# An expert-layer kernel on one core: third layer and transposes of z change places on TensorE

## What was changed

In TensorE's loop `transpose_z(i)` moves behind `third_layer(i - 1, ...)`. The waits for the last two low tiles of W3 move from turn 0 to turn 1, where the first third layer stands. No other engine's instructions change place.

```diff
                 if i + 3 < NB:
                     transpose_x(i + 3)
-                transpose_z(i)
-                if i == 0:
+                if i == 1:
                     low_made(pe, W_TILES - 3)
                     low_made(pe, W_TILES - 1)
                 if i:
                     third_layer(i - 1, of[i - 1])
+                transpose_z(i)
             third_layer(NB - 1, of[NB - 1])
```

## The computation

```python
def _expert_mlp(x, W1, b1, W2, b2, W3, b3):
    h = gelu(einsum('bnd,dh->bnh', x, W1) + b1)      # 128 -> 512
    h = gelu(einsum('bnh,hk->bnk', h, W2) + b2)      # 512 -> 512
    return einsum('bnh,hd->bnd', h, W3) + b3         # 512 -> 128

scores = einsum('bnd,ed->bne', x, expert_tokens)
_, topk_idx = top_k(scores, 2)
for i in range(8):
    w = mean((topk_idx == i), axis=-1, keepdims=True)
    outputs = outputs + _expert_mlp(x, W1[i], b1[i], ...) * w
```

## Baseline

| what | us |
|---|---|
| median of three runs | 419.63 (418.81 to 421.4) |
| span of the profiled execution | 431.4 |
| TensorE busy, matmuls | 311.5 |
| VectorE busy | 271.2 |
| ScalarE busy | 183.2 |
| GpSimd busy | 163.2 |
| L1115, second layer, 276 matmuls | 64.7 busy |

### Its profile

How to read it: one execution, slowest core, us unless ns; L and a number is a source line. 1 busy time by engine, 2 the same in 40 slices (tenths; PEclk the granted TensorE clock), 3 DMA queues, 4 the chain that set the end, 5 groups by cost and what they waited for, 6 DMA issues and landing times.

```text
span 431.4 us, 7928 instructions
## 1 busy us (share of the span) xinstructions
PE 311.5 (72%) x2495; PEld 190.2 (44%) x2495; DVE 271.2 (63%) x709; ACT 183.2 (42%) x406; POOL 163.2 (38%) x185
## 2 busy tenths in 40 slices
PE   1757599999876748544999999999925275786820
PEld 1553244444343213343566666666515243564710
DVE  3587768888857233569777677767665854544513
ACT  7340147766434663402444454455382206335602
POOL 8203004134311999768055222322330472054560
PEclk9966989999998858655999999999985775696975
DMA  5689913434110456411356111010002013111114
GB/s 191 230 211 277 403 72 92 138 92 140 52 49 5 153 186 196 140 44 57 97 183 210 33 33 26 27 32 21 14 21 97 25 50 84 36 47 37 32 40 147
DMA packets 23237, 43.31 MB, mean 100 GB/s; under 512 B 3661, under 2 KB 13612, under 8 KB 23070
## 3 DMA queue, kind: packets, MB, share of 16 engines
q0 software_dynamic: 8336, 26.47, 18.9%
q1 hardware_dynamic: 13758, 13.64, 11.8%
q10 hardware_dynamic: 1104, 2.70, 1.8%
HBM read 27.25 MB, written 15.30 MB: 99 GB/s over the span
## 4 chain that ended last, share of the span: by engine, by line
PE 51%; DVE 20%; issue 8%; DMA 7%; POOL 5%; ACT 5%; another core or an unknown queue 1%; SPq 1%; ACTq 1%; POOLq 0%; DVEq 0%
PE pair L1115 14%; PE bank L1239 4%; PE bank L1012 4%; PE bank L1125 3%; PE bank L1136 3%; PE pair L970 3%; PE pair L1103 3%; DVE mA L1427 3%; PE bank L990 3%; POOL w_sb L663 2%; DMA back<-y_rows 2%; PE pair L1227 2%; POOL y_rows L733 2%; DMA y_rows<-y_sb,id_now 2%; PE bank L1004 2%
## 5 line engine op out<-in xcount | busy, mean ns | idle before, releaser
L1115 PE MATMUL pair<-w_sb,h 128*128 x276 | 64.7, 385 | 6.2 <-DVE h L1550 6.2
L1427 DVE TENSOR_REDUCE mA<-pair 128x2 f32<-128x256 f32 (+3 forms) x64 | 50.8, 821 | 16.6 <-PE pair L972 15.8
L820 ACT ACTIVATE h<-pair,cols 128x128 f32<-128x128 f32 x92 | 26.2, 368 | 79.2 <-PE pair L1103 55.9
L808 ACT ACTIVATE p_ring<-bank 128x512 f32<-128x512 f32 (+1 forms) x88 | 45.4, 563 | 32.6 <-PE bank L993 32.6
L656 POOL DMA_DIRECT2D w_ring<-in_L_ffn_W_dram x24 | 18.3, 765 | 97.4 <-DVE w_sb L1368 76.3
L717 POOL DMA_INDIRECT y_rows<-y_sb,id_now x21 | 25.0, 1190 | 70.5 <-DVE y_sb L1571 68.0
L990 PE MATMUL bank<-qr,kr 128*128 128x512 bf16 (+3 forms) x128 | 36.3, 328 | 8.8 <-ACT p_ring L808 8.6
L684 POOL DMA_INDIRECT x_slots<-sent,slot x32 | 31.8, 994 | 28.6 <-DVE slot L1670 17.1
L1115 PEld LDWEIGHTS pair<-w_sb,h 128*128 128x128 f16 x276 | 25.8, 99 | 36.3 <-issue 8.4
L970 PE MATMUL pair<-kr,qr 128*128 128x128 bf16 (+3 forms) x128 | 33.7, 320 | 7.2 <-DVE mA L1427 6.2
L820 ACT ACTIVATE h<-bank,cols 128x128 f32<-128x128 f32 x92 | 26.6, 392 | 7.2 <-PE bank L1125 7.2
(11 more groups left out here) (298 smaller groups left out, 653.2 us busy)
## 6 DMA issues: line engine op xcount, KB each, us to landing
w_ring<-in_L_ffn_W_dram POOLq DMA_DIRECT2D x24, 512.0 KB, 4.5
x_slots<-w_sb POOLq DMA_DIRECT2D x2, 2064.0 KB, 19.9
fc_sb<-in_L_ffn_c_fc_dram POOLq DMA_DIRECT2D x4, 512.0 KB
cp_sb<-in_L_ffn_c_proj_dram POOLq DMA_DIRECT2D x4, 512.0 KB
back<-y_rows SPq DMA_DIRECT2D x8, 256.0 KB, 3.3
kr<-k_rows SPq DMA_DIRECT2D x8, 204.0 KB
qr<-q_rows SPq DMA_DIRECT2D x8, 192.0 KB
x_slots<-w_sb ACTq DMA_DIRECT2D x1, 1290.0 KB, 7.2
```

Of the source, the lines that this page charges most:

```text
L808: act.activation(p_ring[:, w % P_RING, 0:width], bank(4 + v % 3)[:, 0:width], ACT.Exp).then_inc(exp_done, 1)
L820: ins = act.activation(to[:, c * P:(c + 1) * P], got[:, c * P:(c + 1) * P], ACT.Gelu, bias=cols[:, bass.ds(e * HC + (bias_row + c), 1)], s ...
L1115: ins = mm(bank(3), h1[:, s, hq, k * P:(k + 1) * P], w2_sb[k][wq][:, bass.ds(e * HID, HID)], start=(k == 0 and n == 0), stop=(k == HC - 1 ...
L1427: dve.tensor_reduce(mA[:, b, t, g * G + 2 * hp:g * G + 2 * hp + 2], got[:, :, 0:(t + 1) * P], AX_X, ALU.max).then_inc(a_used, 1)
```

## Measured

New time over old: 0.984, so faster.

The changed kernel takes 412.5 us in the median of four runs (411.46 to 414.11), the kernel before, on the same chip, 419.22 us (418.14 to 421.4). The ratio is 0.984, with a 95% interval of 0.980 to 0.988. The forecast was 412.3 us, so the time agrees to 0.2 us; whether it agrees for the reasons that were given has to be read from the trace.

The account below looks back on a forecast made before the run. TensorE was taken to set the pace, with 0.31 us of no work per block. Savings of 5.7 (blocks 1 to 19), 0.8 (blocks 20 and 21) and 0.8 (last store) sum to 7.3: 419.6 - 7.3 = 412.3 us, range 409.4 to 416.4.

Parts of the forecast that it names:

- The block: First expert layer's loop, blocks 1 to 19: 4.80 us each now, 4.50 after, saving 5.7 us.
- Who waits for the transposes: In a loop block, GELU 2 starts at 4.78 rather than 4.57 us, yet h2 still ends at 7.20.
- The cover of 0.12: VectorE's split of GELU 2: ScalarE ends at 5.94 us, the split starts at 6.06, so 0.12 is spare.
- 0.6 us before anyone notices: Before the third layer: h2 is there 0.65 us ahead of its start, so a later h2 would go unnoticed.
- ring: Transposes of z to h2 to next transposes: 4.2 us, not binding; as rival 4.76 us, time 417.2 us, chance 0.07.
- no new bound: VectorE in a loop block: 3.60 us of work, idle 0.90 us at 4.50 us a block.
- Blocks 20 and 21: Last two full turns of the loop: 9.57 us together now, 8.77 after, saving 0.8.
- Last store: GpSimd's store of block 22: 9.3 us after that block's second layer instead of 10.08, saving 0.8.
- a constant offset that I keep: Whole execution: median of the runs 11.8 us below the profiled one, carried over unchanged to the forecast.
- The holes: TensorE in loop blocks: rival that part of the 0.31 us stays, now at the third layer; 415.0 us, chance 0.17.
- The slower case: Loop: ScalarE or VectorE slips a turn in the ring, from 5.1 us a block, 424 us on; chance 0.04.
- The clock: TensorE after the loop: lower-clock stretches may fall otherwise, to either side; range widened by 2.5 us, no chance given.

Follow-up runs that it names:

- halved GELU: Second GELU in eight pieces of 64 columns instead of four of 128: 418.0 us against the changed kernel's order, 419.5 us in the order before.
- second profile of the changed kernel: The changed kernel run once more, nothing altered: 412.9 us, ratio 0.985 to the kernel before.
- second profile of the kernel before: The kernel before profiled again, unchanged: 419.0 us.
- faster version: Changed kernel with VectorE's split of a W3 tile moved behind split_1 of block 2 in turn 0: 408.7 us, ratio 0.975 to the kernel before.

## Review

### Why the prediction was right, step by step

**The block.** I had 4.48 and took 4.50; it is 4.49. Every start in the sum is met: third layer at 3.37, transposes of z at 268.66 - 264.62 = 4.04, copy of z done at 3.48. The 0.02 that I kept for a float32 weight load behind short matmuls is half there: 0.01.

**Who waits for the transposes.** GELU 2 was forecast at 4.78 and starts at 4.78 (264.92, with its block's start at 260.14). h2 ends at 7.20 (267.34 - 260.14). The cover of 0.12 held. What I said behind it did not: that a late h2 has 0.6 us before anyone notices. I had compared h2 with the start of the third layer's matmuls. But the sequencer begins with the third layer's addresses only when h2 is there, and from then to the weight load of the transposes behind it goes 1.04 to 1.16 us in the blocks of the kernel with the halved GELU in the changed order. In a full block this load comes 268.61 - 267.34 = 1.27 after h2. So the cover is 0.2 us and not 0.65. My own ring of 4.2 us against 4.48 said so.

**VectorE.** I had it idle 0.90 us a block and called it no new bound. That holds in the mean, but its idle time ahead of the copy of z is now under 0.1, so a delay there is not taken up before h2. It shows once, in block 5, which took 4.64 us:

```profile
224.35 0.75 DVE L1548 TENSOR_SCALAR h<-h 128x512 f16<-128x512 f32 x1 [0.81 <-ACT h L820]
...
226.46 0.69 DVE L1560 SCALAR_TENSOR_TENSOR h<-h 128x512 f16<-128x512 f32 x1
...
227.06 0.69 DVE L1540 COPY z<-pair 128x512 f32<-128x512 f32 x1
...
228.28 0.63 PE L1125 MATMUL bank<-ident,z 128*128 128x128 f32 x4
```

The sequencer's rows for the third layer of the same turn:

```profile
L1136 PEldq ALU_OP  x7: 32/32/32, 227.3 to 228.0; - x7
...
L1136 PEldq FUSED_REGOPS  x1: 46/46/46, 227.2 to 227.2; - x1
```

L1548 took 0.75 us instead of 0.43, at a time when GpSimd issues the loads of the second mixture's weights (rows of L704 and L705 lie at 223.23 and 223.95). h2 ended at 227.15, which is 3.05 after the block's start at 224.10 instead of 2.72. The sequencer began with the third layer's addresses then, at 227.2, and the weight load of the transposes came at 228.25, 1.10 after h2, so the transposes stood at 4.18 instead of 4.04. The copy of z did not hold them: it ended at 227.75. In the order before, the third layer started 1.6 us after h2 (4.03 and 2.42), and the 0.6 of the halved GELU cost nothing there. The cause of the longer L1548 was not tested.

**Blocks 20 and 21.** 8.77 was the sum, 8.75 and 8.80 in the two profiles, and 9.57 before.

**Last store.** Here the size was off in the first profile: I had 9.3 after the second layer of block 22, instead of 10.08. The changed kernel's profile has 310.13 - 300.29 = 9.84. Two rows of its timeline and one of busy times by stretch (us, then busy time and count by engine, granted clock, DMA share, GB/s):

```profile
307.46 1.46 PE L1136 MATMUL bank<-w_sb,h 128*128 x12 [2.72 <-DVE h L1560]
...
310.13 1.29 POOL L717 DMA_INDIRECT y_rows<-y_sb,id_now  x1 [3.76 <-DVE y_sb L1571]
...
307.00:309.00 2.00, 1.46 (x12) 1.20 (x12) 0.36 (x2) 2.00 (x5) 0.00 (x0) 0.50 0.06 18
```

The transposes came as forecast, but the last third layer runs at the lower clock, 0.50 in this stretch (1.2 GHz), after 2.72 us in which TensorE was idle, and its record is 1.46 us long instead of 1.01. The term took the length of this layer from a profile in which the clock was still at 1.00 there. In the second profile of the changed kernel it was at 1.00 too, after as long a wait, and the store came at 9.38. The lower clock is no work of the change: the second profile of the kernel before has the 1.46 as well, and its store still came at 10.08, since there it waited for the landing. So the term of 0.8 for the last store was 0.2 in one execution of the changed kernel and 0.7 in the other. That the store of block 22 no longer waits for the landing of the one before it holds: GpSimd waited for VectorE's result at 310.13, where the earlier trace rows has it waiting for the landing.

**The total.** 5.7 + 0.8 + 0.8 = 7.3 were forecast. By the second profile of each kernel it is 5.8 + 0.8 + 0.7 = 7.3 (of the 5.8, 0.2 is block 1, which scatters by more), and the medians differ by 6.7 and 7.5 in two groups of runs. The agreement of the median to 0.2 us is partly luck: single runs of the changed kernel lie between 411.2 and 416.6 us.

**A step that was wrong and did no harm.** I called the 11.8 us between the profiled span and the median "a constant offset that I keep". It was none. The second profile is 1.7 us below its time, and the first was of an execution 14 us longer. Since only the difference was carried over, the sum did not suffer; the profiled span of the changed kernel, forecast at 424.1, came out at 410.6.

**The rivals.** The holes did not stay in part: L1136 starts 0.11 after L1092, although its first address computation waits for h2. The ring doesn't bind, but it is there at the length that was worked out, and 0.6 us on ScalarE were enough to bring back 4.83. The slower case, which needed 4.0 us from transposes to h2, did not come near: that distance is 267.34 - 264.18 = 3.16 in the changed kernel (the transposes of block 13 start at 260.14 + 4.04). The clock cost something at two places that I can name: in the last third layer, and in block 1, where it did so in the order before as well. What it did behind the loop was not taken apart; from the second layer of block 22 to the end the profiles other than the first have 106.2 to 110.9 us.

### What to carry to other kernels

An engine that is 99.9% busy by its records can still have 6% of holes; lay out the starts of one period and compare them with the steps in flow. Between an operation and the transposes that need its result put work whose inputs are already there, and it fills the wait. What it uses up is slack elsewhere. Before taking such slack, add up the ring that the new order closes: here 4.2 us against 4.49, so it paid, and 0.6 us more on a third engine would have eaten it. Count a wait that holds the sequencer from its start and not from the first matmul behind it: that left 0.2 us of cover where 0.65 had been read.

### What was not expected

A third layer that starts from a wait needs 0.93 us to its last matmul's start (0.92 in the kernel with the halved GELU, 259.23 + 1.00 - 0.22 - 259.09), against 0.62 in flow. I put this down to the run-time addresses in TensorE's sequencer, seven computations that stand 0.11 us apart (227.3 to 228.0 in block 5) and begin when h2 ends. It is what gives the ring its length of 1.1 us from h2 to the transposes.

Two executions of one kernel differed by 14 us in their profiled spans with the same pace of the loop. Two profiles of the kernel before were needed to see that what the change does lies in the loop, its last store included.

The split of the W3 tile took 3.14 us beside GpSimd's own tensor work (L662 and L663) and 1.22 us where it stands in the faster version, after these have ended. That the two disturb each other was not tested by itself.
